# An adaLN/FFN kernel: the LoRA term applied through p = x A^T in the front product, and the last two tiles' scales made without GpSimd

**Profile.** One profiled execution on the slowest core, in us unless ns is written; L12 is line 12 of the kernel. 1 busy time (PEld: TensorE's weight loads), 2 busy tenths in 40 slices (PEclk: granted clock), 3 DMA queues, 4 the chain that ended last, 5 costly groups with the idle time before them and its releaser, 6 DMA issues.

```text
span 449.5 us, 6019 instructions
## 1 busy us (share of the span) xinstructions
PE 428.8 (95%) x1958; PEld 348.4 (78%) x1958; DVE 270.8 (60%) x376; ACT 240.0 (53%) x450; POOL 146.0 (32%) x308
## 2 busy tenths in 40 slices
PE   8999987999999996999999989999999999999992
PEld 7888865777887885788888778888778888878881
DVE  4866477897487863676154767515576723464555
ACT  5725333588894755455751645584264558233431
POOL 3390173020022002722005663101666200287324
PEclk9999999999999997999999999999999999999997
DMA  7763643377243302000002500000340000022002
GB/s 258 301 242 101 224 176 135 141 256 260 93 187 142 120 2 93 0 0 1 1 0 104 194 11 0 1 1 1 144 162 0 0 0 0 0 96 93 1 1 93
DMA packets 12876, 40.87 MB, mean 91 GB/s; under 512 B 1842, under 2 KB 1842, under 8 KB 11828
## 3 DMA queue, kind: packets, MB, share of 16 engines
q1 hardware_dynamic: 12420, 37.42, 23.0%
q10 hardware_dynamic: 432, 3.15, 1.7%
HBM read 34.79 MB, written 5.77 MB: 90 GB/s over the span
## 4 chain that ended last, share of the span: by engine, by line
issue 44%; PE 23%; POOL 16%; DVE 7%; DMA 4%; ACT 2%; SPq 1%; POOLq 1%; DVEq 0%; ACTq 0%
PE bank L1031 12%; PE bank L1044 9%; POOL root L473 4%; POOL raw L494 3%; DMA a_pool<-stage_l 2%; DVE bias L814 1%; POOL raw L500 1%; POOL var L471 1%; POOL var L476 1%; POOL corr L472 1%; POOL rstd L477 1%; DMA gb<-in_gb_rows 1%; PE bank L1177 1%; ACT h_h L537 1%; DVE work L854 1%
## 5 line engine op out<-in xcount | busy, mean ns | idle before, releaser
L1031 PE MATMUL bank<-stage_h,z_h 128*128 128x512 f32 x192 | 78.0, 406 | 3.8 <-DVE z_l L955 3.8
L1031 PE MATMUL bank<-stage_h,z_l 128*128 128x512 f32 x192 | 76.4, 398 | 0.0
L1031 PE MATMUL bank<-stage_l,z_h 128*128 128x512 f32 x192 | 76.0, 396 | 0.0
L713 ACT ACTIVATE bank<-work 128x512 f32<-128x512 f32 x64 | 38.3, 599 | 57.3 <-DVE work L949 28.8
L471 POOL TENSOR_TENSOR var<-sumsq,eps_sum 128x2 f32<-128x2 f32 (+1 forms) x33 | 7.8, 237 | 185.8 <-ACT bank L713 185.8
L949 DVE SCALAR_TENSOR_TENSOR work<-bank,rstd,bias 128x512 f32<-128x512 f32 x48 | 36.0, 750 | 47.1 <-PE bank L1031 46.5
L704 ACT ACTIVATE z_h<-bank 128x512 fp32r<-128x512 f32 x48 | 28.6, 596 | 49.2 <-PE bank L1177 49.2
L1031 PE MATMUL bank<-x_h,mb_h 128*128 128x512 f32 x128 | 50.5, 394 | 0.2
L1031 PE MATMUL bank<-x_h,mb_l 128*128 128x512 f32 x128 | 50.0, 391 | 0.0
L1031 PE MATMUL bank<-x_l,mb_h 128*128 128x512 f32 x128 | 49.8, 389 | 0.0
L1031 PEld LDWEIGHTS bank<-stage_h,z_h 128*128 128x128 f32 x192 | 36.7, 191 | 11.1 <-DVE z_l L955 4.5
(11 more groups left out here) (158 smaller groups left out, 936.5 us busy)
## 6 DMA issues: line engine op xcount, KB each, us to landing
raw<-in_ent SPq DMA_DIRECT2D x24, 512.0 KB, 3.7
work<-in_ent SPq DMA_DIRECT2D x8, 512.0 KB, 3.8
raw<-in_xr SPq DMA_DIRECT2D x4, 1024.0 KB, 5.7
out<-raw SPq DMA_DIRECT2D x16, 256.0 KB, 2.5
raw<-in_path SPq DMA_DIRECT2D x6, 512.0 KB, 3.1
amp<-in_xt ACTq DMA_DIRECT2D x3, 1024.0 KB, 4.9
fold<-in_ap SPq DMA_DIRECT2D x8, 256.0 KB, 6.0
amp<-in_wc SPq DMA_DIRECT2D x4, 256.0 KB, 5.6
```

The costliest lines, as they stand in the source:

```text
L713: nc.scalar.activation(bank[SQUARE_BANK][:, :], work[:, i, :], ACT.Square, accum_out=sumsq[:, n:n + 1]).then_inc(sq_done, 1)
L1031: last = nc.tensor.matmul(dst, a, b, start=n == 0, stop=n == len(passes) - 1)
```

**Old kernel.**

| what | value |
|---|---|
| median of three runs (lowest, highest) | 450.82 us (450.11, 451.67) |
| the profiled execution: its time, the span of its profile | 451.35 us, 449.5 us |
| busy in the span: PE, DVE, ACT, POOL | 428.8, 270.8, 240.0, 146.0 us |
| PE passes of the old correction | 32, mean 477 ns |
| GpSimd's square root, share of the chain that ended last | 4% |
| granted PE clock, 172 to 182 us; 185 to 250 us | 0.66; 1.00 |
| starts of PE passes apart, full clock; in the stretch at 176 us | 0.23 us; 0.43 us |

**Reference program.**

```python
H = einsum('btd,od->bto', x, W)                     # conditioning, LoRA
xa = einsum('btd,brd->btr', x, A[adapter_idx])
x1 = H + einsum('btr,bor->bto', xa, Bm[adapter_idx]) * scalings[adapter_idx][:, None, None]
amp = sigmoid(x1 @ amp_w + amp_b)
ph = tanh(x1 @ ph_w + ph_b) * pi
h = (cos(ph) + sin(ph)) * amp
for l in range(2):
    h = layer_norm(h + (h @ ent_w[l] + ent_b[l]) @ ent_pw[l] + ent_pb[l], ln3_g[l], ln3_b[l])
    t = einsum('bsd,pdf->pbsf', h, path_w[l]) + path_b[l][:, None, None, :]
    h = layer_norm(h + sum_p(t * (cos(phase[l]) + sin(phase[l]))), ln4_g[l], ln4_b[l])
out = x + h
```

**Patch.** The front no longer differs between batches: `fold` is split once, in steps 4 to 7 of the first layer. For each batch, eight passes multiply `a_stack` (columns: A high three times, A low once) with x high and x low into 64 rows of p, ScalarE copies them as the high part and VectorE makes the low part of one 16-row group; each front slice ends with one pass more, `q_stack` by `p_stack`. The scaling moves from A to the product with Bm. A is loaded for all batches at once, `gb` lies in `fold`, x of batch 1 is loaded by SyncE, and the three loops over batches are unrolled. The scales of tiles 2 and 3 of the last stage are made by ScalarE's square root and five VectorE operations.

```diff
-        a_stack = sb("a_stack", [P, D], F32R)
+        a_stack = sb("a_stack", [P, B * KT, 4, RANK], F32R)
+        p_stack = sb("p_stack", [P, T], F32R)
+        a_raw = sb("a_raw", [P, B, KT * RANK])
...
-        LORA_STEP = {6: 1, 7: 2, 8: 3, 9: 4, 10: 5, 11: 6, 12: 7, 13: 8}
-        LORA_LAG = 3
+        FOLD_AT, X_FIRST = RING, 2 * RING
+        P_STEP = 11
...
-                q_rows, a_rows = [rows[bass.ds(adapter[bb], 1)].rearrange("o h r c -> (o h r) c")
-                                  for rows in (q_pool, a_pool)]
-                sp.dma_start(q_stack[0:2 * RANK, :].bitcast(F32), q_rows).then_inc(stack_in, 16)
-                sp.dma_start(q_stack[2 * RANK:3 * RANK, :].bitcast(F32), q_rows[0:RANK]).then_inc(stack_in, 16)
-                sp.dma_start(a_stack[0:RANK, :].bitcast(F32), a_rows[0:RANK]).then_inc(stack_in, 16)
-                sp.dma_start(a_stack[RANK:3 * RANK, :].bitcast(F32), a_rows).then_inc(stack_in, 16)
+                rows = q_pool[bass.ds(adapter[bb], 1)].rearrange("o h r c -> (o h r) c")
+                sp.dma_start(q_stack[0:2 * RANK, :].bitcast(F32), rows).then_inc(stack_in, 16)
+                for j in (2, 3):
+                    sp.dma_start(q_stack[j * RANK:(j + 1) * RANK, :].bitcast(F32), rows[0:RANK]).then_inc(stack_in, 16)
...
+                    for bb in range(B):
+                        sp.dma_start(a_raw[:, bb, :], aa[bass.ds(adapter[bb], 1)].rearrange(
+                            "o p c -> (o p) c")).then_inc(a_in, 16)
...
-                if with_next:
-
-                    sp.wait_ge(l_mm, b * NSLICE + NSLICE)
-                    load_stack(b + 1)
+                if b + 2 < B:
+
+                    sp.wait_ge(s_mm, (b + 2) * NSLICE)
+                    load_stack(b + 2)
...
+            sp.wait_ge(llo, KT)
+            sp.dma_start(gb, gb_rows.partition_broadcast(P)).then_inc(gb_in, 16)
+            sp.wait_ge(s_mm, NSLICE)
+            load_stack(1)
             sp.wait_ge(acc_done, acc_value(L * FT))
             sp.dma_start(res, xr[0]).then_inc(res_in, 16)
+            sp.wait_ge(hlo, KT)
+            sp.dma_start(amp[:, :, :], xt[1]).then_inc(x_in, 16)
             for b in range(B):
                 batch(b, b < B - 1)
...
                     if with_next or st < STAGES - 1:
                         token_scale(b, st, 2)
                     else:
-                        token_scale(b, st, 2, 1)
-                        token_scale(b, st, 3, 1)
+                        pass
...
-            def lora_high(bb, c, place):
-
-                act.wait_ge(lsum_done, bb * ITEMS + c)
-                k, q = lora_tile(c)
-                nc.scalar.activation(mb_h[:, k, q], place[c % 2], ACT.Copy).then_inc(lhi, 1)
+            def front_high(m):
+
+                act.wait_ge(q_mm, 2)
+                act.wait_ge(m_dve, m + 1)
+                nc.scalar.activation(mb_h[:, m, :], fold[:, m, :], ACT.Copy).then_inc(lhi, 1)
+
+            def p_high(bb, source):
+                act.wait_ge(p_mm, bb + 1)
+                nc.scalar.activation(p_stack[0:4 * RANK, :], source[0:4 * RANK, :], ACT.Copy).then_inc(p_hi, 1)
...
-                nc.scalar.activation(q_h[:, h * D:(h + 1) * D], bank[h][:, :], ACT.Copy).then_inc(q_hi, 1)
-
-            act.wait_ge(scaled_a, 1)
-            nc.scalar.activation(am_h[:, :], a_raw, ACT.Copy).then_inc(a_split, 1)
+                nc.scalar.activation(q_h[:, h * D:(h + 1) * D], bank[h][:, :], ACT.Copy,
+                                     scale=col[:, SCALE:SCALE + 1]).then_inc(q_hi, 1)
+            act.wait_ge(a_in, B * 16)
+            adapters = a_raw[:, :, :].rearrange("p b (k r) -> p (b k) r", r=RANK)
+            for j in range(3):
+                nc.scalar.activation(a_stack[:, :, j, :], adapters, ACT.Copy).then_inc(a_split, 1)
...
+                if FOLD_AT <= k < FOLD_AT + KT:
+                    front_high(k - FOLD_AT)
+                if X_FIRST <= k < X_FIRST + KT:
+                    x_high(0, k - X_FIRST)
...
+            def root_last(b, i):
+
+                n = (STAGES - 1) * NT + i
+                if i == 0:
+                    nc.scalar.activation(unread[:, :], half_pi[:, :], ACT.Sqrt)
+                if i >= 2:
+                    act.wait_ge(sq_done, b * 16 + n + 1)
+                    nc.scalar.activation(root[:, n:n + 1], sumsq[:, n:n + 1], ACT.Sqrt,
+                                         bias=eps_sum[:, 0:1]).then_inc(rooted, 1)
+
             def batch(b, with_next, first=False):
                 if first:
                     act.wait_ge(stage_done, STAGES * KT)
-                if with_next:
+                if 0 < b < B - 1:
                     act.wait_ge(hlo, b * KT + KT)
-                    act.dma_start(amp[:, :, :], xt[bass.ds(b + 1, 1)].rearrange(
-                        "a p k t -> (a p) k t")).then_inc(x_in, 16)
+                    act.dma_start(amp[:, :, :], xt[b + 1]).then_inc(x_in, 16)
                 seq = order(with_next)
                 for pos, (kind, one, two) in enumerate(seq):
                     if first and pos - 1 in SPREAD_AT:
                         z_high(b, *seq[pos - LAG][1:])
                     if kind == "Y":
...
-            def lora_sum(bb, c, place, source):
-
-                k, q = lora_tile(c)
-                if c > 2:
-                    dve.wait_ge(llo, bb * ITEMS + c - 2)
-                dve.wait_ge(l_mm, bb * NSLICE + c)
-                nc.vector.tensor_tensor(place[c % 2], source, fold[:, k, q], ALU.add).then_inc(lsum_done, 1)
-
-            def lora_low(bb, c, place):
-                k, q = lora_tile(c)
-                dve.wait_ge(lhi, bb * ITEMS + c)
-                nc.vector.tensor_tensor(mb_l[:, k, q], place[c % 2], mb_h[:, k, q].bitcast(F32),
+            def front_low(m):
+                dve.wait_ge(lhi, m + 1)
+                nc.vector.tensor_tensor(mb_l[:, m, :], fold[:, m, :], mb_h[:, m, :].bitcast(F32),
                                         ALU.subtract).then_inc(llo, 1)
+
+            def p_low(bb, source):
+                dve.wait_ge(p_hi, bb + 1)
+                low = slice(2 * RANK, 3 * RANK)
+                nc.vector.tensor_tensor(p_stack[low, :], source[low, :], p_stack[low, :].bitcast(F32),
+                                        ALU.subtract).then_inc(p_lo, 1)
...
+            def scale_last(b, i):
+
+                n = (STAGES - 1) * NT + i
+                c = slice(n, n + 1)
+                dve.wait_ge(sq_done, b * 16 + n + 1)
+                own.inc(nc.vector.tensor_scalar(var[:, c], sumsq[:, c], D * EPS, None, ALU.add))
+                dve.wait_ge(rooted, i - 1)
+                own.inc(nc.vector.reciprocal(root[:, c], root[:, c]), dve)
+                own.inc(nc.vector.scalar_tensor_tensor(corr[:, c], root[:, c], root[:, c], var[:, c], ALU.mult,
+                                                       ALU.mult), dve)
+                own.inc(nc.vector.tensor_scalar(corr[:, c], corr[:, c], -0.5 * math.sqrt(D), 1.5 * math.sqrt(D),
+                                                ALU.mult, ALU.add), dve)
+                own.inc(nc.vector.tensor_tensor(rstd[:, c], root[:, c], corr[:, c], ALU.mult), dve)
+
             def finish_last(b, i):
                 n = (STAGES - 1) * NT + i
                 dve.wait_ge(gained, b * NT + i + 1)
                 dve.wait_ge(res_done, b * NT + i + 1)
-                dve.wait_ge(r_done, b * 8 + n // 2 + 1 + (i == NT - 1))
+                if i < 2:
+                    dve.wait_ge(r_done, b * 8 + n // 2 + 1)
...
-                            if two >= 2:
-                                finish_last(b, two - 2)
+                            if two == 2:
+                                finish_last(b, 0)
+                                finish_last(b, 1)
+                                scale_last(b, 2)
...
+                    scale_last(b, 3)
...
-            def lora_product(bb, c, dst):
-
-                k, half = lora_tile(c)
-                if c == 1:
-                    pe.wait_ge(stack_in, 64 * (bb + 1))
-                nc.tensor.matmul(dst, a_stack[:, k * P:(k + 1) * P], q_stack[:, half], start=True,
-                                 stop=True).then_inc(l_mm, 1)
+            def p_product(bb, dst):
+
+                pe.wait_ge(xlo, bb * KT + KT)
+                passes = [(k, part) for k in range(KT) for part in (x_h, x_l)]
+                for n, (k, part) in enumerate(passes):
+                    last = nc.tensor.matmul(dst[0:4 * RANK, :],
+                                            a_stack[:, bb * KT + k, :, :].rearrange("p j r -> p (j r)"),
+                                            part[:, k, :], start=n == 0, stop=n == len(passes) - 1)
+                last.then_inc(p_mm, 1)
...
-                if k in LORA_STEP:
-                    c = LORA_STEP[k]
-                    if c > 2:
-                        pe.wait_ge(lsum_done, c - 2)
-                    lora_product(0, c, bank[c % 2][:, :])
+                if k == P_STEP:
```

(163 more changed lines are left out.)

**Predicted.** TensorE was taken as the limit, busy for 428.8 of 449.5 us. The terms 7.3 - 5.0 - 2.4 - 5.9 - 1.3 = -7.3 us bring 450.8 to 443.5 us, range 440.5 to 447.5.

**Effect.** Run time went down by 1.7%.

The changed kernel takes 443.18 us (442.63 to 443.57) against 450.6 us for the kernel before beside it: a ratio of 0.983, with a 95% interval of 0.981 to 0.985. The span of the profile falls by more than the median time, from 449.5 to 441.4 us, as the profiled execution of the kernel before, with 451.35 us, is one of its slower ones.

A forecast was written before the change was run, and what follows sets the result against it.

The forecast's parts named there:

- The added passes: TensorE's stream: 64 passes added (14.7 us), 32 of the old correction gone (7.4 us), so it grows by 7.3 us.
- The waits in the first layer: First layer: five places where the old correction waits for VectorE's sums, 3.6 us shown, about 5 us with restarts, end.
- The load of x: Start of the batches: SyncE loads x of batch 1 earlier, giving back 3.4 us of TensorE wait and 2.5 us of clock.
- the clock's part: Start of the batches: granted clock stays up, so twelve passes no longer take 0.43 instead of 0.23 us, gaining 2.5 us.
- The loads of `a_stack`: Later batches: these loads held them up for 2.2 us; new loads are issued a batch ahead, which makes 2.4 us.
- The end: Last tiles: VectorE's 1.77 us wait for GpSimd gives way to five small operations, saving about 1.3 us after tile 3's delay.
- The loops: Unrolled loops should not matter: their boundaries show under 0.3 us of idle TensorE beyond the waits named.

**Why the prediction was right.**

The kernel became 7.4 us faster (450.6 to 443.18 us), where 443.5 us was forecast. Main cause: TensorE was the limit and its waits ended, 14.2 us of them: 6.4 us for the old correction's sums in the first layer, 4.9 us at the load of x (alone it gave 4.3 us of time), 2.9 us for the loads of `a_stack`; 32 more passes took 7.1 us back, and the shorter end gave 1.0 us. That is 8.1 us of span, 449.5 to 441.4 us, where the forecast had 7.3. That the total came so close is in part luck: 1.4 us too little for the first layer and 1.0 us too much for x nearly cancel. Each step in turn:

**The added passes.** The forecast put 64 new passes against 32 old ones, 7.3 us at 0.23 us. In layer 0 the eight passes for p (1.88 us) replace the eight old ones. The two timelines show +1.5 us in layer 1; in each of three batches eight more passes are put at 1.87 us, which makes 7.1 us, and what is left of a batch's change counts as waits. With the last pass of every slice left out of the changed kernel (and with it the LoRA term of the output) the same four stretches became 2.0 and three times 1.9 us shorter, 7.7 us for 32 passes. So nothing hid them: TensorE was busy for 95% of the span even before. The 0.5 us between 2.0 and 1.5 in layer 1 stay unassigned; four traces of kernels with the old correction differ there by as much (66.2 to 66.7 us).

**The waits in the first layer.** Forecast as 5.0 us, measured as 6.4 us. The term was mis-sized: besides the five waits for VectorE's sums there was one more at the start of layer 1, whose first pass needed all sums (84.81 to 92.44 us before, 7.63 us; the same passes take 6.24 us after). The forecast also didn't say why the sums were late. Two runs on the kernel before did: with four banks instead of two for the correction passes nothing was gained (450.2 against 450.37 us), the wait only moved to the low parts of the ring; with ScalarE's high part of each sum put one ring step later, at the same work, the kernel took 444.11 against 449.44 us. The cause was a round trip in program order between ScalarE and VectorE of 3.9 to 4.1 us a step, against 2.96 us that TensorE needs. The Trainium skill ("TensorE: Matmul & The Clock Gate", Part 1, "Architectural detail") says that ScalarE and VectorE work strictly first in, first out; the traces agree, for ScalarE sat idle for over 2.3 us in front of a sum while its next ring tile stood behind.

**The load of x.** Forecast as 5.9 us: a wait of 3.4 us, as ScalarE sat until its queue's load of the next batch's x had landed, and a fallen clock behind it. SyncE now issues this load at 149.14 us, where ScalarE issued it at 168.08, and nothing waits for it. Moved alone in the kernel before, the load gave 4.3 us of time (446.09 against 450.37 us) and batch 0 became 4.9 us shorter; put back alone in the kernel after, it brought the time from 443.18 to 446.67 us. The mechanism was right, the size was off in two ways. First, a wait of 1.0 us for the row sum of a bias stands behind the twelve passes; ScalarE makes that sum behind other operations. In the kernel before it is hidden under the slow passes: 3.4 + 2.5 - 1.0 is 4.9 us. Second, the clock's part is not a fixed price. Behind the same stall all twelve passes ran at the 1.2 GHz level in the trace of before (2.5 us) and again in the trace with the high parts later, seven in the trace with the load put back (1.6 us), and none in the trace with four banks. There the wait of 1.0 us shows, and batch 0 takes 68.95 us where it took 70.30 before: all the slow passes cost 1.35 us net. The mean granted clock over the span is 0.986 and 0.987 in the traces with twelve slow passes, 0.991 with seven and 0.995 with none. In the 22 executions of the kernel before that stand beside the experiments it runs from 0.987 to 0.996, so the trace from which the forecast took its twelve passes is at the costly end. The granted clock of the kernel before in that stretch and in the one just ahead of the stall (busy us of PE, PEld, DVE, ACT, POOL; then the clock):

```profile
160.00:170.00 10.00, 10.00 (x47) 8.14 (x46) 6.95 (x10) 7.16 (x20) 0.00 (x0) 1.00 0.08 29
...
176.00:181.00 5.00, 5.00 (x13) 3.84 (x13) 2.58 (x4) 2.58 (x7) 2.11 (x8) 0.50 0.00 0
```

A full engine at 1.00, then the idle stretch, then 0.50 with PE busy throughout. The same page of the Trainium skill (Part 1, "What's actually happening") says of the start of a kernel that the number of slow matmuls varies from run to run of one kernel. Here it varies behind a stall in the middle: four kernels with the same stall (3.39 us, in one 3.36) show 12, 12, 7 and 0.

**The loads of `a_stack`.** Forecast as 2.4 us; batches 1 and 2 got longer by 0.2 and 0.6 us where eight more passes cost 1.87, so 2.9 us. Two waits of 0.18 us for a low part of z, gone as well, are in it. This reading is of the traces, with no run of its own.

**The end.** Forecast as 1.3 us, measured as 1.0 us from the last pass to the end (8.96 to 7.92 us); with the two scales put back on GpSimd alone these were 8.95 us again and VectorE waited 1.76 us for GpSimd. As foreseen, the five small operations for tile 2's scale hold tile 3 back: VectorE takes it up 0.9 us after its last pass is through (433.88 to 434.77 us), against about 0.03 us before.

**The loops.** Taken as free, and no stretch of the account has anything left for them; they were not unrolled by themselves.

In total the LoRA part is worth little by itself: 9.3 us of waits ended and 7.1 us of passes came, 2.2 us net, while the moved load gives 4.9 us in these traces. The waits in the first layer and the one for x can both be ended without new passes: the later high part gave 5.3 us and the moved load 4.3 us, each alone in the kernel before. If they add up, that is 9.6 us, more than the 7.4 us of the whole change; this is an estimate, as the two together were not tried.

**What to carry to other kernels.**

Where TensorE is nearly full, price a rewrite in passes first and then ask of each wait that it ends whether an order or an earlier load would end it too: here one moved load and one operation placed a step later gave 4.3 and 5.3 us each without a single pass more. A wait names the last releaser, not the cause; follow the releasers back until the same engine comes up again, and if the turn is longer than the consumer's step, more buffers don't help, a shift in one engine's program order can. And slow passes behind a stall can hide the next wait: take off what stands behind them before counting them, and look at the granted clock of more than one execution, since their number varies.

**What the runs showed of the hardware.**

After an idle stretch of 3.39 us TensorE ran slow (0.43 instead of 0.23 us a pass, granted clock 0.50) for twelve passes in one execution and for seven in another; after the same 3.39 us in a third no pass was slow (0.23 us, granted clock 1.00), and after 3.36 us in a fourth it was twelve again. Stall and slow passes together thus took 5.9, 5.0 and 3.4 us in the first three, before what they hid is taken off. Waits of 0.5 to 0.9 us, five within 17 us, did not lower the granted clock (1.00 from 60 to 80 us).
